# Attention layer in twelve steps per sequence, with the work on the neighbouring sequences between the score groups

### Which function is being tuned?

```python
def _L1_attn_ref(x, Wq, bq, Wk, bk, Wv, bv, Wo, bo, lq1, lk1, lq2, lk2, g_subln):
    ...
    H, Hkv, hd = (NUM_HEADS, NUM_KV_HEADS, HEAD_DIM)      # 16, 8, 16
    q = (x @ Wq + bq).reshape(B, T, 2 * H, hd).transpose(0, 2, 1, 3)
    ...
    scores = jnp.einsum('bhtd,bhsd->bhts', q, k)
    scores = jnp.nan_to_num(scores + causal)
    probs = jax.nn.softmax(scores.astype(jnp.float32), axis=-1).astype(scores.dtype)
    ...
    aw = probs[:, :, 0] - lam * probs[:, :, 1]
    attn = jnp.einsum('bhts,bhsd->bhtd', aw, v)
    rms = jax.lax.rsqrt(jnp.mean(attn * attn, axis=-1, keepdims=True) + EPS)
    attn = attn * rms * g_subln
    ...
    return attn @ Wo + bo
x = _layernorm(x + _L1_attn_ref(x, ...), axis=-1)
```

### What does the change do?

All of it is in `attention_layer`. The layer is a row of calls `sequence(b, par)` of twelve steps, from b = -1 to B + 1. Beside the scores of sequence b, its steps hold the turning of x and the projections of sequence b + 1, the last quads of mixing and values of sequence b - 1, and the closing work of sequence b - 1; the final row scaling (`close`) is that of b - 2. That work uses two banks of its own, `job_ps`; the banks for transposes and for values, `tr_ps` and `pv_ps`, shrink from two banks to one each. Queries, keys and values have two buffers each. The closing work is done in halves, the reciprocals and coefficients of a whole quad at once, and those of the first totals of half a sequence at once. The diff below is cut to its core (blank lines are dropped, too); `turn_back`, `turn_attention` and `project_out` become one-bank halves like `project`, each with its wait by `free`.

```diff
-        tr_ps, pv_ps = bank("tr_ps", 2), bank("pv_ps", 2)
+        ring = lambda n, name, shape: [sb(f"{name}{i}", shape) for i in range(n)]
+        bank = lambda name: local.enter_context(nc.psum_tensor(f"at_{name}", [P, 512], F32))
+        tr_ps, pv_ps, job_ps = bank("tr_ps"), bank("pv_ps"), [bank(f"job_ps{i}") for i in range(2)]
+        q, keys, v = ring(2, "q", [P, KT, L]), ring(2, "keys", [P, KT, 2, L]), ring(2, "v", [P, NT, VW])
+        prob = [ring(4, "prob_first", [P, 2, 2, P]), ring(4, "prob_last", [P, 2, 2, L])]
+        neg_top, c = ring(4, "neg_top", [P, 8]), ring(2, "c", [P, 2, NT, 2])
+        total = [ring(2, f"total{r}_", [P, PAIRS_A, NT, 2]) for r in range(2)]
+        mixed, mixed_t = ring(4, "mixed", [P, 2, EW]), ring(8, "mixed_t", [P, EW])
+        attn_raw, inv_l0 = sb("attn_raw", [P, KT, L]), sb("inv_l0", [P, NT, HEADS])
+        attn, sq = sb("attn", [P, NT, DM]), sb("sq", [P, NT, DM])
...
-        def over_sequences(eng, early, heads, late):
-            for f in early:
-                f(0)
-            heads(0, none, lambda f: f(1))
-            with eng.Fori(1, B - 1) as b:
-                heads(b, lambda f: f(b - 1), lambda f: f(b + 1))
-            heads(B - 1, lambda f: f(B - 2), none)
-            for f in late:
-                f(B - 1)
+        by_tile = lambda ps: ps[:].rearrange("p (t c) -> p t c", c=L)
+        by_head = lambda t, half: t[:].rearrange("p i (g h d) -> p g i h d", g=2, d=VD)[:, half]
+        over_d = lambda t: t.rearrange("p i (h o) -> p i h o", o=1).to_broadcast([P, NT, 8, VD])
+        exists = lambda b: not isinstance(b, int) or 0 <= b < B
+        def wait_for(eng, sem, count):
+            if not (isinstance(count, int) and count <= 0):
+                eng.wait_ge(sem, count)
+        def over_sequences(eng, sequence):
+            sequence(-1, 1)
+            sequence(0, 0)
+            sequence(1, 1)
+            with eng.Fori(1, B // 2 - 1) as i:
+                for par in range(2):
+                    sequence(2 * i + par, par)
+            sequence(B - 2, 0)
+            sequence(B - 1, 1)
+            sequence(B, 0)
+            sequence(B + 1, 1)
...
+            FREED = (((0, 1, lambda b: (xt_lo, 2 * b + 3)), (2, 0, lambda b: (attn_scaled, 2 * b - 1)), (4, 0, lambda b: (attn_scaled, 2 * b)),
+                      (5, 1, lambda b: (keys_done, KT * b + 6)), (7, 0, lambda b: (attn_lo, 2 * b)), (9, 1, lambda b: (v_done, b + 2)),
+                      (11, 0, lambda b: (summed, 2 * b))),
+                     ((1, 1, lambda b: (xt_lo, 2 * b + 4)), (3, 1, lambda b: (q_done, KT * b + 6)), (4, 1, lambda b: (q_done, KT * b + 8)),
+                      (6, 0, lambda b: (attn_lo, 2 * b - 1)), (8, 1, lambda b: (keys_done, KT * b + 8)), (10, 0, lambda b: (summed, 2 * b - 1))))
+            def free(b, bank, s):
+                for back in range(3):
+                    for at, ahead, freed in reversed(FREED[bank]):
+                        if (back or at < s) and exists(b - back + (1 if ahead else -1)):
+                            pe.wait_ge(*freed(b - back))
+                            return
...
+            def project(b, s, w, n, bank):
+                if exists(b + 1):
+                    free(b, bank, s)
+                    pe.wait_ge(xt_lo, 2 * (b + 2))
                     for u in range(2):
                         m = 2 * n + u
                         for t in range(KT):
-                            last = split_matmul(pe, ps[:, u * L:(u + 1) * L], [y[:, t, m * P:(m + 1) * P] for y in w],
+                            last = split_matmul(pe, job_ps[bank][:, u * L:(u + 1) * L], [y[:, t, m * P:(m + 1) * P] for y in w],
                                                 [y[:, t, :] for y in xt], u + t == 0, t == KT - 1, check=False)
                     last.then_inc(projected, 1)
-                return part
...
-                def turn(p):
+            def turn(b, p, h):
+                if exists(b):
+                    n = 2 * p + h
                     pe.wait_ge(mixed_done, PAIRS_A * b + p + 1)
-                    for h in range(2):
-                        n = 2 * p + h
-                        if n >= 2:
-                            pe.wait_ge(mixed_kept, HEADS * b + n - 1)
-                        for g in range(EW // P):
-                            last = pe.transpose(tr_ps[:, h * 512 + g * P:h * 512 + (g + 1) * P],
-                                                mixed[p % 4][:, h, g * P:(g + 1) * P], k.ident[:])
-                        last.then_inc(mixed_turned, 1)
...
+            def values(b, par, quad):
+                if exists(b):
                     if quad == 0:
-                        pe.wait_ge(summed, b)
+                        pe.wait_ge(v_done, b + 1)
+                    if quad % 2 == 0:
+                        wait_for(pe, raw_kept, 2 * b + quad // 2)
                     pe.wait_ge(mixed_kept, HEADS * b + 4 * (quad + 1))
...
-                for quad in range(QUADS + 2):
-                    if quad < QUADS:
-                        score(quad, 0)
-                    if 0 <= quad - 2:
-                        values(quad - 2)
-                    if quad < QUADS:
-                        score(quad, 1)
-                    if 0 <= quad - 1 < QUADS:
-                        turn(2 * quad - 2)
-                    if quad == 0:
-                        last_one(turn_attention)
-                    if quad < QUADS:
-                        score(quad, 2)
-                    if quad == 0:
-                        last_one(project_out)
-                    if 0 <= quad - 1 < QUADS:
-                        turn(2 * quad - 1)
-                    if quad == QUADS:
-                        next_one(turn_x)
-                next_one(q_parts[0])
-                turn_back()
-                next_one(q_parts[1])
-                for part in k_parts:
-                    next_one(part)
-                next_one(project_values)
...
+            def sequence(b, par):
+                jobs = ((lambda: turn_x(b, 0),), (lambda: turn_x(b, 1),), (lambda: turn_back(b, 0),),
+                        (lambda: project(b, 3, k.w_q, 0, 1),),
+                        (lambda: turn_back(b, 1), lambda: project(b, 4, k.w_q, 1, 1)),
+                        (lambda: project(b, 5, k.w_k, 0, 0),), (lambda: turn_attention(b, 0),), (lambda: turn_attention(b, 1),),
+                        (lambda: project(b, 8, k.w_k, 1, 1),), (lambda: project_values(b),),
+                        (lambda: project_out(b, 0),), (lambda: project_out(b, 1),))
+                for quad in range(QUADS):
+                    c, _, cq = quad_ago(b, par, quad, 1)
+                    for n in range(3):
+                        score(b, par, quad, n)
+                        if n == 0:
+                            values(*quad_ago(b, par, quad, 2))
+                        else:
+                            turn(c, 2 * cq + n - 1, 0)
+                        for job in jobs[3 * quad + n]:
+                            job()
+                        if n:
+                            turn(c, 2 * cq + n - 1, 1)
...
+            def keep(b, p, h):
+                if exists(b):
+                    n = 2 * p + h
+                    act.wait_ge(mixed_turned, HEADS * b + n + 1)
+                    wait_for(act, pv_done, QUADS * b + p // 2 - 1)
+                    act.copy(mixed_t[n % 8][:], tr_ps[:, 0:EW]).then_inc(mixed_kept, 1)
+            def sequence(b, par):
+                for quad in range(QUADS):
+                    c, _, cq = quad_ago(b, par, quad, 1)
+                    for n in range(3):
+                        if n:
+                            keep(c, 2 * cq + n - 1, 0)
+                        if (quad, n) == (1, 0):
+                            square(b, 0)
+                        if (quad, n) == (1, 2):
+                            square(b, 1)
+                        exps(b, par, quad, n)
+                        if quad == 0 and n < 2:
+                            split_x(b, n)
+                        if (quad, n) == (1, 0):
+                            keep_raw(b - 1, 1)
+                            bias_queries(b, par, 0)
+                        if (quad, n) == (1, 1):
+                            bias_queries(b, par, 1)
+                        if quad == 2 and n < 2:
+                            split_attention(b, n)
+                        if (quad, n) == (3, 0):
+                            keep_raw(b, 0)
+                        if n:
+                            keep(c, 2 * cq + n - 1, 1)
...
+            def weigh(b, par, quad):
+                if exists(b):
+                    dve.wait_ge(exp_done, UNITS * b + 6 * (quad + 1))
+                    step = Steps(dve, c_steps, 2 * (QUADS * b + quad))
+                    first, second = (total[r][par][:, 2 * quad:2 * quad + 2] for r in range(2))
+                    step(dve.reciprocal(c[quad % 2][:], second))
```

(257 more changed lines are left out.)

183 lines of the change are left out of this document (40 added, 143 removed).

### What did one profiled run look like?

How to read it: one execution, slowest core, us unless ns; L and a number is a source line. 1 busy time by engine, 2 the same in 40 slices (tenths; PEclk the granted TensorE clock), 3 DMA queues, 4 the chain that set the end, 5 groups by cost and what they waited for, 6 DMA issues and landing times. The chain is left out here.

```text
span 2950.7 us, 58445 instructions
## 1 busy us (share of the span) xinstructions
PE 2420.1 (82%) x20777; PEld 1732.9 (59%) x20777; DVE 1944.3 (66%) x3864; ACT 1085.9 (37%) x2600; POOL 839.3 (28%) x740
## 2 busy tenths in 40 slices
PE   4699999999999999957455878888861688988888
PEld 4587777787878787833223444444431566666666
DVE  6556666657565756548785555665556887878884
ACT  3444434343434343433342554554442321122121
POOL 0044444443444444432121011111112432223331
PEclk8899999999999999979767887777775899999999
DMA  5400000000000000043131000000002400000000
GB/s 187 149 1 1 22 0 21 0 21 8 14 21 0 21 0 15 0 145 111 55 119 65 1 22 21 21 21 21 21 15 86 129 22 22 22 21 17 23 1 15
DMA packets 59518, 109.24 MB, mean 37 GB/s; under 512 B 4436, under 2 KB 13808, under 8 KB 58640
## 3 DMA queue, kind: packets, MB, share of 16 engines
q1 hardware_dynamic: 59408, 107.75, 10.6%
HBM read 86.77 MB, written 20.97 MB: 37 GB/s over the span
## 5 line engine op out<-in xcount | busy, mean ns | idle before, releaser
L130 PE MATMUL bc_ps<-xt_hi,win_hi 128*128 128x256 bf16 x1024 | 279.9, 273 | 0.0
L130 PE MATMUL bc_ps<-xt_lo,win_hi 128*128 128x256 bf16 x1024 | 279.9, 273 | 0.0
L130 PE MATMUL bc_ps<-xt_hi,win_lo 128*128 128x256 bf16 x1024 | 279.8, 273 | 0.0
L727 POOL TENSOR_TENSOR ys_lo<-y,ys_hi 128x256 bf16<-128x256 f32 x128 | 86.0, 671 | 609.8 <-ACT ys_hi L598 609.8
L722 POOL TENSOR_TENSOR mixs_lo<-mix,mixs_hi 128x768 bf16<-128x768 f32 x128 | 210.7, 1646 | 135.2 <-ACT mixs_hi L594 135.2
L591 ACT ACTIVATE decay<-decay 128x768 f32<-128x768 f32 x128 | 108.2, 846 | 297.4 <-DVE decay L631 297.4
L1537 DVE TENSOR_REDUCE at_neg_top<-at_s_ps 128x2 f32<-128x512 f32 (+1 forms) x192 | 122.1, 684 | 115.8 <-PE at_s_ps L1366 115.7
L618 DVE TENSOR_TENSOR xv_lo<-xz_ps,xv_hi 128x256 bf16<-128x256 f32 x128 | 54.2, 423 | 216.3 <-ACT th L589 216.3
L616 DVE TENSOR_TENSOR bc_lo<-bc_ps,bc_hi 128x512 bf16<-128x512 f32 x128 | 88.4, 691 | 138.9 <-ACT bc_hi L586 135.6
L130 PE MATMUL xz_ps<-win_lo,xt_hi 128*128 (+1 forms) x1024 | 178.1, 219 | 0.0
L130 PE MATMUL xz_ps<-win_hi,xt_lo 128*128 (+1 forms) x1024 | 178.1, 219 | 0.0
(11 more groups left out here) (409 smaller groups left out, 7724.5 us busy)
## 6 DMA issues: line engine op xcount, KB each, us to landing
in_rows<-in_L_attn_W_in_dram SPq DMA_DIRECT2D x16, 1024.0 KB, 5.5
out_rows<-in_L_attn_W_out_dram SPq DMA_DIRECT2D x4, 1024.0 KB, 11.8
x_sb<-in_x_dram SPq DMA_DIRECT2D x8, 512.0 KB, 4.4
res<-in_x_dram SPq DMA_DIRECT2D x8, 512.0 KB, 3.7
x_scratch<-res SPq DMA_DIRECT2D x8, 512.0 KB, 2.8
cx_x<-x_scratch SPq DMA_DIRECT2D x8, 512.0 KB, 4.7
cx_c<-in_ctx_dram SPq DMA_DIRECT2D x8, 512.0 KB, 5.6
cx_res<-x_scratch SPq DMA_DIRECT2D x8, 512.0 KB, 3.8
```

Source lines behind the costliest of these rows:

```text
L130: last = pe.matmul(out, lhs[i], rhs[j], start=start and n == 0, stop=stop and n == len(PARTS) - 1, skip_group_check=not check)
L727: pool.tensor_tensor(ys[1][:], y[:], ys[0][:], ALU.subtract).then_inc(y_lo, 1)
```

### How fast was the old version?

| | us |
|---|---|
| time, median of 3 runs | 2945.26 (2941.18 to 2953.71) |
| time of the profiled execution | 2952.55 |
| span of the profiled execution | 2950.7 |
| TensorE busy | 2420.1 (82%) |
| VectorE busy | 1944.3 (66%) |
| ScalarE busy | 1085.9 (37%) |
| GpSimd busy | 839.3 (28%) |

### What did the forecast say?

TensorE was to set the period: 56 to 67 us busy plus 5 to 8 us of waits, taken as 65 us instead of 77. Seven turnovers at 12 us plus the ends save about 90 us: 2856 us, between 2805 and 2925.

### Faster or slower?

Change in run time: -4.3%.

The kernel takes 2819.86 us after the change (2817.25 to 2826.87) against 2948.06 us before it on the same chip: the ratio is 0.957, with a 95% interval of 0.9541 to 0.9598. That is 128 us less; forecast were 2856 us and some 90 us less.

A forecast was written before the change was run, and what follows sets the result against it.

The forecast's parts named there:

- The stretch of 16 us goes: Between two sequences' scores, TensorE's 16 us of projections go among the score steps and must fit the others' idle time.
- TensorE sets the new period: Per sequence: TensorE busy 56 to 67 us by clock, plus 5 to 8 us of waits, 61 to 75, taken 65.
- Saving per turnover and the ends: Attention layer: 12 us saved per sequence, 84 us at seven turnovers, a few more from the ends, about 90 us.
- Waits at the ends of a sequence: ScalarE's 17.0 us of waits for maxima were placed in the 61 us outside the projection stretch.
- The small VectorE steps: About 14 VectorE steps of about 0.2 us dropped per sequence, some 3 us; half-sized pieces with waits added.
- The single transpose bank: Transposes of mixed probabilities share one bank; a pair's second head waits for ScalarE's copy, twice in most steps.
- The rival, projections at the low clock: Projections double to 32 us, single bank adds waits in eight steps: period 79 us, 2960 us; chance of slower 0.08.

The follow-up runs named there:

- projections together: Kernel after the change, with only turning x and the next sequence's five projections moved into one stretch behind the last score step: 2889.98 us, ratio 0.9792.

### Why was the prediction right, and where it missed?

**The cause.** The largest part, about half of the gain, is that the projections of the next sequence run among the score steps instead of in a stretch of their own. With only them moved back behind the steps the kernel took 2889.98 us, 70 us more than the 2819.86 us after the change. About a quarter is that the last quads of a sequence are no longer drained before the next one starts, and the rest comes with the smaller parts of the change. Runs that undo the parts, each as its difference from the kernel before measured beside it:

| kernel | us against before |
|---|---|
| last quads drained in their own sequence, and projections together | -30 |
| projections together only | -61 |
| last quads drained only | -94 |
| the change whole | -128 |
| the change, with coefficients by pair | -109 |

Read downward, interleaving the projections is worth 64 us with the quads drained (from -30 to -94) and 67 us with them carried (from -61 to -128); carrying the last quads into the next sequence is worth 31 or 35 us. The parts add up almost freely. The remaining 30 us come with the new banks, the halves, the coefficients, and the new places of the closing work; no run put it back where it was. The coefficients done a quad at a time are 19 to 22 of them, if they are worth in that kernel what they are in the kernel after. The last 8 to 11 us were not isolated. One thing in them can be seen: before the change the output projection ran in one piece ahead of a score group, and VectorE waited 7.5 us for those scores; with the projection in halves its longest wait for scores was 3.2 us in the kernel of the first row of the table.

**The stretch of 16 us goes: right.** The prediction said that the work of the 16 us in which TensorE projects alone would fit idle time of the other engines. With it put back, the stretch took 16.2 us and the steps 49.3 us; mixed, they take 58.1 us.

**TensorE sets the new period: borne out in part, and too long in size.** The prediction put TensorE's busy time at 56 to 67 us and the period at 61 to 75 us, with 65 us as the likeliest. TensorE was busy 53.93 us of 58.1 us, with 4.2 us idle instead of 5 to 8. The term that was mis-sized is TensorE's busy time: it was taken between a clock that stayed at 0.78 and one that rose to 0.9, and the clock was 0.94. That TensorE alone sets the period does not hold either: with 14 more small VectorE instructions in each sequence the kernel took 22 us more. The clock fell in that run too, so whether the period follows VectorE's work directly or through the clock is open.

**Saving per turnover and the ends: both missed, in opposite directions.** The prediction took 12 us at each of seven turnovers from a sequence to the next, and a few more from the ends of the layer. The stores of the eight results show both (in each line, start of the first and of the last), first before, then after the change:

```profile
L1298 SPq DMA_DIRECT2D x_scratch<-at_res x8: 393/396/405, 1722.6 to 2232.1; - x8
L1303 SPq DMA_DIRECT2D x_scratch<-at_res x8: 383/396/405, 1734.3 to 2107.0; - x8
```

The seven turnovers took 509.5 and 372.7 us, so each saved 19.5 us on average. From the layer's first transposes of x (1589.4 and 1594.8) to the first store it took 133.2 and 139.5 us: the ends cost 6 us instead of giving some. With a few us from the ends in place of that cost, the time would have come out at the lower edge of the stated range, 2805 us; that it lies well inside is in part two errors that ran against each other.

**Waits at the ends of a sequence: missed.** The prediction booked the whole gain to the 16 us stretch, and named the 17.0 us that ScalarE waited for maxima as waits outside it. One of them, 9.5 us long, was ScalarE's idle time from the middle of that very stretch to the first scores behind it. The drain and the refill of the three engines got no term. With every sequence drained by itself the kernel took 2857.26 us, 37 us more.

**The small VectorE steps: right in number, left out of the sum.** 14 fewer instructions of about 0.2 us were counted, some 3 us a sequence, but not added since TensorE was to set the period. With the coefficients done by pair again the kernel took 2841.51 us, 22 us more, which is their full price (with the granted clock lower, 0.89 against 0.94). Yet VectorE is busy as long after the change as before it, 45.1 against 45.4 us a sequence: the closing work in halves and one instruction that now meets GpSimd (below) add what the coefficients save.

**The single transpose bank: the wait that was named is hidden by the jobs.** The prediction let the transposes of a pair's second head wait for ScalarE's copy of the first. TensorE's idle time before these transposes (behind the last bar) over the whole layer, before the change, after it, and with all jobs (projections and closing work) moved behind the steps:

```profile
L1376 PE MATMUL at_tr_ps<-ident,at_mixed 128*128 128x128 f32 x384 | 73.8, 344 | 29.8 <-DVE at_mixed L1551 16.6 <-ACT at_mixed_t L1479 13.2
L1425 PE MATMUL at_tr_ps<-ident,at_mixed 128*128 128x128 f32 x384 | 74.4, 309 | 38.3 <-DVE at_mixed L1587 25.7 <-ACT at_mixed_t L1515 12.3
L1425 PE MATMUL at_tr_ps<-ident,at_mixed 128*128 128x128 f32 x384 | 76.5, 314 | 72.5 <-ACT at_mixed_t L1515 48.0 <-DVE at_mixed L1583 22.9
```

Waits for ScalarE's copies are 12.3 us after the change against 13.2 us before. The change puts its jobs between the transposes of the two heads; with no job there the same waits are 48.0 us. What grew is the other side, ScalarE's wait for transposes, from 3.7 to 9.9 us a sequence. With the last quads drained and the projections together TensorE's waits for the copies are 34.8 us, and still that kernel took 30 us less than the kernel before; what the single bank costs alone was not measured.

**The rival, projections at the low clock: did not happen.** In the three thirds of a sequence after the change the granted clock was 0.90 to 1.00, and a query projection's matmul took 286 ns on average, against 281 ns before the change; the longest, in either kernel, took 421 ns. In the kernel before, the clock was at its lower level (0.50, 1.2 GHz) where TensorE had just idled for other engines, and TensorE was then full or nearly so. Two windows of that kernel:

```profile
1787.00:1792.00 5.00, 2.27 (x13) 1.11 (x14) 3.93 (x11) 4.72 (x23) 0.41 (x1) 0.50 0.00 0
1792.00:1797.00 5.00, 5.00 (x20) 2.57 (x18) 1.77 (x5) 1.87 (x10) 0.00 (x0) 0.50 0.00 0
```

By the Trainium skill ("TensorE: Matmul & The Clock Gate", § What's actually happening) the low state is the default and activity releases it; the trace agrees, with 0.78 in the sequence before and 0.94 in the one whose gaps are filled with projections. The clock is not the whole story: with extra matmuls in the kernel before, it rose from 0.76 to 0.88 and the time grew by 17.5 us.

### What carries over to other kernels?

Where one engine works alone for a stretch while the others hand work round in small steps elsewhere, put that stretch's work between the steps: here 16.2 us of projections cost 8.8 us there. Price it by a run that moves only this work back, which brought back 70 us here; with the closing work moved along it was 131 us. In a loop in which engines wait on each other in turn, do not count small instructions on the less busy engines as free: here 14 of 0.2 us a sequence came back in full, 22 us. Give the drain and refill at each turn of the loop a term of its own (here 31 to 37 us in all). Where two transposes share a bank, put other work between them.

### What did the runs show of the hardware?

One of VectorE's coefficient instructions, 0.23 us as a rule, took 1.75 or 1.76 us in six of the eight sequences after the change. The timeline of the kernel after (start, duration) shows what ran beside it:

```profile
1928.31 2.34 POOL L1691 TENSOR_TENSOR at_res<-at_res,b_o 128x1024 f32<-128x1024 f32 x1
1928.69 0.19 DVE L1579 RECIPROCAL at_c<-at_total 128x8 f32<-128x8 f32 x1
1928.92 1.75 DVE L1580 SCALAR_TENSOR_TENSOR at_c<-at_total,neg_lam,at_c 128x8 f32<-128x8 f32 x1
```

It ends at 1930.67, within 0.02 us of the end of GpSimd's addition (1928.31 plus 2.34 is 1930.65), while the reciprocal before it, under the same addition, took its usual 0.19 us. This fits the Trainium skill ("SBUF — State Buffer", § Who interferes with whom): a VectorE instruction with two SBUF inputs contends with a GpSimd instruction that reads SBUF, for a port that is an exclusive lock, and one with at most one SBUF input, outside the modes that use both ports, does not. With all jobs moved behind the steps the two no longer met, and the same instruction averaged 0.227 us over 32 instead of 0.514 us. No run moved the addition alone, so what the 1.5 us a sequence cost the kernel is open.
